# A vision tower with two routed expert layers: barriers between its stages replaced by single waits, and first-stage orders moved on VectorE and GpSimd

### What does this kernel compute?

```python
h = tok(x)                                    # patches of 3*28*28 = 2352 values @ W (128) + b, class token in front, * pos_embed
                                              # 64 images x 65 tokens x 128
# layer 0: gated recurrence over the 64 images, then a mixture of experts
n  = layernorm(h)
z, g = split(n @ W_in.T + b_in);  g = sigmoid(g)
s_t  = (g*A)_t * s_(t-1) + (B*z)_t            # lax.scan over the first axis
h = h + layernorm(n + s @ W_out.T + b_out) * gamma + beta
t = layernorm(h)
top2 of t @ router_w.T + router_b (8 experts), weights = softmax(top2)
h = h + sum over the two experts of weight * (silu(h1)*h2) @ fc2_e.T + fc2_b_e,  h1, h2 = split(t @ fc1_e.T + fc1_b_e)
# layer 1: masked attention with 8 heads, then a block with attention and a mixture of experts
h = h + attn(layernorm(h))
t = layernorm(x + attn2(x)) * ln1_g + ln1_b,  x = layernorm(h)
h = h + max(softmax(t @ gate_W + gate_b)) * (gelu(t @ W1_e + b1_e) @ W2_e + b2_e),  e = argmax
```

### Which lines change?

The three barriers and the semaphore behind them are taken out; each engine goes from stage to stage by the waits of single tensors that the stages have already. The ring of expert weights (up_w) moves to the end of the shared buffer (arena). The tails (rows of padding behind each expert's rows) are written as soon as the places of the tails are known, under a semaphore of their own, and the bounds on the loaded register value are dropped. In the first stage, the 12 operations that choose the experts of group i-3 no longer stand between the operations of the recurrence on VectorE but ahead of the judging of the norm; on GpSimd, three scatters stand ahead of the first power of the norm (before: five), seven between the first and the second (before: the sum with the output bias; five scatters stood at the end of the step), and the two sums with rows stand at the end.

```diff
--- before.py
+++ after.py
@@ -48,6 +48,7 @@
 HALF = GI // 2 * S
 CAP = B * S + ET
 ROW = 2 * D + 2
+UPN = 4 * D + 4
 R_W, R_ID = 2 * D, 2 * D + 1
 CHOOSE = (12, 6)
 SETTLE = 5
@@ -185,7 +186,7 @@
         assert at <= 2 * (KF + 1) * 512
 
         at = 0
-        up_w, at = carve(at, 128, (RING, 4 * D + 4))
+        up_w = carve(2 * (KF + 1) * 512 - RING * UPN, 128, (RING, UPN))[0]
         rows_in, at = carve(at, ET, (RING, ROW))
         rowsT, at = carve(at, D, (2, ET))
         silu_h, at = carve(at, 128, (2, 2 * ET))
@@ -251,9 +252,9 @@
         s_regions = sem("regions_empty_again")
         s_second = [sem(f"second_rows_scattered{k}") for k in range(2)]
         s_tails = sem("tails_written")
+        s_tail_rows = sem("tail_places_ready")
         s_scattered = sem("rows_scattered")
         s_experts = sem("expert_constants_loaded")
-        phase_done = sem("phase_done")
         loads = []
 
         def load(dst, src):
@@ -634,6 +635,11 @@
                                       ps[0:TP, 6, 256:256 + T * E].rearrange("p (t e) -> p t e", e=E),
                                       route_b[:, 0:1, :].broadcast_to([TP, T, E]), ALU.add)\
                        .then_inc(q["logit_ready"], 1)
+                if has3:
+                    stand(dve, q["logit_ready"], i - 2)
+                    for k in range(CHOOSE[0]):
+                        choose(dve, 0, i - 3, k)
+                    weigh(i - 3)
                 if has2:
                     g = i - 2
                     judge(dve, g)
@@ -651,47 +657,28 @@
                     dve.tensor_tensor(ht, y[:, :, :], hb[:, :, :], ALU.add).then_inc(q["h_ready"], 1)
                     stand(dve, q["h_ready"], g + 1)
                     norm_stats(dve, n_out, ht, 2 * g + 2)
-                if has3:
-                    stand(dve, q["logit_ready"], i - 2)
                 if has1:
                     g = i - 1
                     dve.wait_ge(q["zg_mm"], g + 1)
                     after(dve, q["scanned"], g)
-                    choosing = iter(range(CHOOSE[0]) if has3 else ())
-
-                    def choose_next(n=1):
-                        for _, k in zip(range(n), choosing):
-                            choose(dve, 0, i - 3, k)
-
-                    choose_next()
                     dve.tensor_copy(bz[:, :, 0], states[:, :, GI])
                     dve.tensor_scalar(bz[:, :, 1:GI + 1].rearrange("p s (k b) -> p k b s", k=2),
                                       ps[:, 2:4, 0:HALF].rearrange("p k (b s) -> p k b s", s=S),
                                       cols[:, C_BZ:C_BZ + 1], cols[:, C_B:C_B + 1], ALU.add, ALU.mult)
-                    choose_next()
                     dve.wait_ge(q["gate_ready"], g + 1)
                     dve.tensor_scalar(ga[:, :, 1:GI + 1].rearrange("p s b -> p b s"),
                                       gate[:, :].rearrange("p (b s) -> p b s", s=S), cols[:, C_A:C_A + 1], None,
                                       ALU.mult).then_inc(q["bz_ready"], 1)
-                    choose_next()
                     dve.wait_ge(q["bz_ready"], g + 1)
                     after(dve, q["state_ready"], g)
                     dve.tensor_tensor_scan(states[:, :, :].rearrange("p s b -> p (s b)"),
                                            ga[:, :, :].rearrange("p s b -> p (s b)"),
                                            bz[:, :, :].rearrange("p s b -> p (s b)"), 0.0, ALU.mult, ALU.add)\
                        .then_inc(q["scanned"], 1)
-                    choose_next()
                     if has(i, 0, G):
                         read_patches(i, par)
-                    choose_next(CHOOSE[0])
-                    if has3:
-                        weigh(i - 3)
                 elif has(i, 0, G):
                     read_patches(i, par)
-                elif has3:
-                    for k in range(CHOOSE[0]):
-                        choose(dve, 0, i - 3, k)
-                    weigh(i - 3)
                 if has2:
                     g = i - 2
                     norm_apply(dve, n_out, xf, h_tok[:, bass.ts(g, T), :], 2 * g + 2).then_inc(q["xf_ready"], 1)
@@ -717,19 +704,16 @@
                     g = i - 4
                     pool.wait_ge(q["xfT_kept"], g + 1)
                     pool.wait_ge(q["weight_ready"], g + 1)
-                    scatter(pool, 0, g, 0)
                     after(pool, s_second[g % 2], 16 * T * (g // 2))
                     pool.tensor_copy(second[:, g % 2, :, D + 1], row_ids[:, 1, bass.ts(g, T)])\
                         .then_inc(q["second_ids"], 1)
+                    scatter(pool, 0, g, 0, 0, 3)
                 if has(i, 2, G + 2):
                     norm_spread(pool, n_out, 2 * (i - 2) + 1, eps_shrunk2)
-                if has(i, 1, G + 1):
-                    g = i - 1
-
-                    pool.wait_ge(q["norm_ready"], g + 1)
-                    after(pool, q["out_read"], g)
-                    pool.tensor_tensor(xb[:, :, :], xn[:, 0], rows[:, R_BOUT:R_BOUT + 1, :].broadcast_to([TP, T, D]),
-                                       ALU.add).then_inc(q["xb_ready"], 1)
+                if has(i, 4, G + 4):
+                    scatter(pool, 0, i - 4, 0, 3, T)
+                    pool.wait_ge(q["second_ids"], i - 3)
+                    scatter(pool, 0, i - 4, 1)
                 if has(i, 2, G + 2):
                     norm_spread(pool, n_out, 2 * (i - 2) + 2)
                 if has(i, 1, G + 1):
@@ -738,10 +722,10 @@
                     pool.tensor_tensor(hb[:, :, :], h_tok[:, bass.ts(g, T), :],
                                        rows[:, R_BETA:R_BETA + 1, :].broadcast_to([TP, T, D]),
                                        ALU.add).then_inc(q["hb_ready"], 1)
-
-                if has(i, 4, G + 4):
-                    pool.wait_ge(q["second_ids"], i - 3)
-                    scatter(pool, 0, i - 4, 1)
+                    pool.wait_ge(q["norm_ready"], g + 1)
+                    after(pool, q["out_read"], g)
+                    pool.tensor_tensor(xb[:, :, :], xn[:, 0], rows[:, R_BOUT:R_BOUT + 1, :].broadcast_to([TP, T, D]),
+                                       ALU.add).then_inc(q["xb_ready"], 1)
 
             pool.tensor_copy(rowbuf[:, :, R_ID], row_ids[:, 0, :]).then_inc(q["ids_ready"], 1)
             pool.wait_ge(q["ids_ready"], 1)
@@ -819,11 +803,11 @@
                     ins = dve.tensor_copy(slot[:, 0:K, ts], place[:, 0:K, ts])
             ins.then_inc(q["settled"], 1)
 
-        def scatter(pool, layer, g, k):
+        def scatter(pool, layer, g, k, first=0, end=T):
 
 
             pool.wait_ge(rs[layer]["settled"], SETTLE * (g + 1))
-            for t in range(g * T, (g + 1) * T):
+            for t in range(g * T + first, g * T + end):
                 if layer:
                     row = rowbuf[:, t, :]
                 else:
@@ -846,7 +830,7 @@
                 dve.wait_ge(q["step"], count[0])
 
             dve.wait_ge(q["settled"], SETTLE * G)
-            dve.tensor_copy(tail_row[:, :], next_row[0:1, :])
+            dve.tensor_copy(tail_row[:, :], next_row[0:1, :]).then_inc(s_tail_rows, 1)
             then(dve.tensor_tensor(re[4], next_row[:, :], regions[:, :], ALU.subtract))
 
             then(dve.tensor_scalar(counted_i[:, 0, :], re[4], float(ET - 1), None, ALU.add))
@@ -874,10 +858,10 @@
 
         def write_tails(act, layer):
 
-            act.wait_ge(s_tiles, layer + 1)
+            act.wait_ge(s_tail_rows, layer + 1)
             width = ROW if layer else D + 2
             for e in range(E):
-                row = act.value_load(tail_row[0:1, e:e + 1], min_val=e * CAP, max_val=e * CAP + B * S)
+                row = act.value_load(tail_row[0:1, e:e + 1])
                 act.dma_start(d[f"slots{layer}"][bass.ds(row, ET), :], tails[:, layer, ROW - width:ROW]).then_inc(s_tails, 16)
 
 
@@ -1636,11 +1620,6 @@
                     pool.wait_ge(q["weight_ready"], i - 3 - G)
                     scatter(pool, 1, i - 4 - G, 0)
 
-        def barrier(eng, number):
-
-            eng.drain().then_inc(phase_done, 1)
-            eng.wait_ge(phase_done, 5 * number)
-
         block = ctx.enter_context(nc.Block())
 
         @block.sync
@@ -1648,14 +1627,11 @@
             p1_sync(sp)
             sp.dma_start(down_w[:, :, 0:UNITS[0], :], d["down0"]).then_inc(s_experts, 16)
             sp.dma_start(bias2[:, :, :], d["bias2_0"]).then_inc(s_experts, 16)
-            barrier(sp, 1)
             experts_sync(sp, 0)
             all_results(sp, 0)
-            barrier(sp, 2)
             attention_sync(sp)
             sp.dma_start(down_w[:, :, :, :], d["down1"]).then_inc(s_experts, 16)
             sp.dma_start(bias2[:, :, :], d["bias2_1"]).then_inc(s_experts, 16)
-            barrier(sp, 3)
             experts_sync(sp, 1)
             all_results(sp, 1)
 
@@ -1663,13 +1639,10 @@
         def _(pe):
             pe.wait_ge(s_made, 8)
             p1_tensor(pe)
-            barrier(pe, 1)
             pe.wait_ge(s_tiles, 1)
```

(11 more changed lines are left out.)

### Where does the old version spend its time?

One profiled execution on the slowest core, in us unless ns is written; L12 is line 12 of the kernel. 1 busy time (PEld: TensorE's weight loads), 2 busy tenths in 40 slices (PEclk: granted clock), 3 DMA queues, 4 the chain that ended last, 5 costly groups with the idle time before them and its releaser, 6 DMA issues. The chain is left out here.

```text
span 948.9 us, 22686 instructions
## 1 busy us (share of the span) xinstructions
PE 719.6 (76%) x7296; PEld 532.8 (56%) x7297; DVE 599.6 (63%) x2121; ACT 381.9 (40%) x1039; POOL 383.6 (40%) x405
## 2 busy tenths in 40 slices
PE   5999988873200999993588898888888898408997
PEld 2445545543200888883255666566666666308996
DVE  0179789888630667674567676667888857513453
ACT  0112212212110455451476667676665553004553
POOL 0213476666671455553112111121334535742444
PEclk9999989985555999997699999999999987557999
DMA  9955556200023788872211300000000001157882
GB/s 369 368 203 204 215 227 240 67 19 18 25 63 114 189 230 219 223 220 53 61 47 24 135 2 2 2 2 3 3 3 25 25 16 34 41 156 195 227 223 77
DMA packets 58921, 108.47 MB, mean 114 GB/s; under 512 B 10003, under 2 KB 36035, under 8 KB 55627
## 3 DMA queue, kind: packets, MB, share of 16 engines
q1 hardware_dynamic: 46224, 86.67, 29.1%
q0 software_dynamic: 8064, 15.99, 5.4%
q10 hardware_dynamic: 4539, 4.60, 1.6%
HBM read 89.66 MB, written 17.55 MB: 113 GB/s over the span
## 5 line engine op out<-in xcount | busy, mean ns | idle before, releaser
L448 PE MATMUL ps<-arena,wp 128*128 128x512 f32 (+1 forms) x304 | 143.4, 616 | 11.5 <-DMA wp<-in_wp 11.5
L319 POOL TENSOR_SCALAR spread<-mv 104x5 f32<-104x5 f32 x40 | 9.7, 242 | 309.2 <-DVE mv L306 309.0
L976 PE MATMUL ps<-arena 128*128 128x128 f32 x896 | 123.5, 282 | 0.2 <-ACT arena L1008 0.2
L976 PEld LDWEIGHTS ps<-arena 128*128 128x128 f32 x896 | 112.0, 196 | 2.0 <-issue 1.0
L954 POOL DMA_INDIRECT results<-arena,row_of x72 | 69.6, 967 | 81.1 <-DVE arena L1055 80.8
L984 PE MATMUL ps<-down_w,arena 128*128 x608 | 96.6, 293 | 7.0 <-issue 3.1
L448 PEld LDWEIGHTS ps<-arena,wp 128*128 128x128 f32 (+1 forms) x304 | 57.1, 197 | 74.0 <-issue 69.6
L831 POOL DMA_INDIRECT slots<-rowbuf,slot x80 | 83.0, 1037 | 28.6 <-issue 20.1
L984 PEld LDWEIGHTS ps<-down_w,arena 128*128 128x128 f32 x608 | 77.6, 192 | 16.9 <-issue 14.3
L967 PE MATMUL ps<-ident,arena 128*128 128x128 f32 x112 | 31.8, 286 | 67.5 <-DMA arena<-slots 66.6
L1039 DVE SCALAR_TENSOR_TENSOR arena<-ps,arena 128x128 f32<-128x128 f32 x144 | 43.9, 347 | 51.4 <-ACT arena L1014 49.8
(11 more groups left out here) (196 smaller groups left out, 1505.8 us busy)
## 6 DMA issues: line engine op xcount, KB each, us to landing
arena<-in_xa SPq DMA_DIRECT2D x24, 1536.0 KB, 9.2
arena<-in_up SPq DMA_DIRECT2D x112, 258.0 KB
arena<-slots SPq DMA_DIRECT2D x40, 129.0 KB
arena<-slots SPq DMA_DIRECT2D x72, 65.0 KB
arena<-results SPq DMA_DIRECT2D x16, 260.0 KB
down_w<-in_down SPq DMA_DIRECT2D x1, 2048.0 KB, 9.6
slots<-rowbuf,slot POOLq DMA_INDIRECT x80
wp<-in_wp ACTq DMA_DIRECT2D x3, 384.0 KB, 17.4
```

What stands on the lines that cost most here:

```text
L448: last = pe.matmul(ps[:, par, :], wp[0:rows_n, c, :], xs[0:rows_n, par, c, :], start=(c == 0), stop=(c == KF))
L976: last = pe.matmul(ps[:, bank + r % 2, at * ET:(at + 1) * ET], up_w[:, r, f * D:(f + 1) * D], rowsT[:, r % 2, :], start=True, stop=True)
```

### How long did it take before?

| | |
|---|---|
| time, three runs | 948.6, 952.45, 960.03 us; median 952.45 us |
| the profiled execution | 950.64 us, span 948.9 us |
| PE, DVE, ACT, POOL busy | 719.6, 599.6, 381.9, 383.6 us |
| first stage, one step (150 to 177 us): PE, DVE, POOL busy | 23.59, 22.63, 18.49 of 27 us |
| steps behind the last patches (204 to 265 us): PE, DVE, POOL busy | 21.4, 46.2, 41.8 of 61 us |
| 265 to 306 us: PE, DVE, POOL busy | 0.65, 6.58, 18.77 of 41 us |
| 451 to 466 us: PE, DVE, POOL busy | 5.51, 7.61, 4.30 of 15 us |
| 820 to 858 us: PE, DVE, POOL busy | 6.69, 11.50, 18.10 of 38 us |

### What was expected?

Bound by three stage handovers with TensorE idle, and by VectorE in the first stage; 12 + 8 + 4 + 6 + 3 = 33 us off 952.45 gives 919, plus 2 us: 921 us, 8 in 10 between 909 and 935.

### Did it help?

Faster: a run takes 3.4% less time than it did.

The changed kernel takes 919.62 us (median of four runs, 916.61 to 928.27), the kernel before 952.52 us beside it (948.6 to 960.03): the ratio is 0.966, with a 95% interval of 0.957 to 0.975. The forecast was 921 us, in a range of 909 to 935.

What follows compares the result with a forecast made beforehand.

Steps and rivals of the forecast that it cites:

- First handover: Passage to the first experts: TensorE starts near 294 instead of 306.4, without drain, barrier and weight fetches between; 12 us less.
- Second handover: From last result scatter (439.1) to reads of the results (446.0): without the drain they start 2 us after it; 4 us less.
- Third handover: Passage to the second experts: last scatter at 842.7, TensorE at 849 instead of 857.5 by the first passage's sum; 8 us less.
- 2 us in the sum for this effect: Added because 2 MB of weights move while rows are scattered and row fetches queue behind them; 2 us more.
- Steps of the first stage: Expert ranking fills VectorE's wait for GpSimd, three scatters instead of five precede the first power; 1.5 us in four steps, 6 us.
- Behind the last patches: Steps after the last patches, bound by small orders and successive 1.3 us scatters: GpSimd fills idle time with scatters; 3 us less.
- The forecast's case for a slower kernel: Seven scatters between GpSimd's powers: eight steps grow 3 us, weights delay scatters 10 us a handover; 963 us; over 1% slower 0.02.

### Why was the prediction right, and where its reasons were wrong?

The main cause of the gain is that the handovers between the stages became shorter: with both engines' old orders in the first stage and only the new handovers the kernel took 932.0 us, 21 of the 33 us. Their largest piece is that the first expert weights now move while rows are still being scattered. With the weights fetched only after the rows had landed, and no barrier, the kernel took 931.7 us instead of 919.6; in the trace this put back 8.2 us at the first experts and 4.9 at the second, 13.1 us. The other 12 us come from the new orders of the first stage, GpSimd's above all.

- **First handover, 12 us forecast, 12.6 measured.** The forecast had the weights already there, then 2 us for the last scatter to land and 2.8 us for the row fetch. That holds: the row fetches are issued 2.4 us after the end of the last scatter, and TensorE starts 2.1 us later. Of the 12.6 us, 4.4 are drain and barrier, 8.2 the fetches.
- **Second handover, 4 us forecast, 4.7 measured.** The forecast had the reads of the results start 2 us after the last result scatter; they start 1.3 us after it, before the change 6.0.
- **Third handover, 8 us forecast, 6.3 measured.** The term was mis-sized in one step, the landing of the last scatter: put at 2 us behind the scatter's end, it kept the row fetches back for 5.2 us (5.76 us from issue to landing) while 2 MB of weights moved. With only two weight blocks fetched early this was 2.2 us (2.76 from issue), and TensorE started 4.5 us after the last scatter instead of 7.6. The miss is larger than the two totals show: the forecast's own addends give 9.0 us, which it rounded down to 8. The forecast had put 2 us in the sum for this effect, at no place in particular; it cost about 3 us, all at this handover. The fetches start 12 us before the last scatter ends at the first experts, where nothing was late, and 7 us before it here.
- **Steps of the first stage, 6 us forecast, 7.3 measured, by another mechanism.** (The last read of patches came 7.3 us earlier; from the first read to the last, the loop became 8.4 us shorter.) The two "powers" are GpSimd's: each gives one norm of the group its factor, and VectorE can go on only with it, after the first one with the small judging operation (`in_range`). The forecast had the choice of experts fill the time in which VectorE waited for GpSimd, with three scatters instead of five ahead of the first power. Neither step carried the gain. With VectorE's new order alone the loop took 173.7 us, before 173.9: filling a wait gained nothing while the result waited for came no earlier; on top of GpSimd's new order it brought 2.3 us. With five scatters ahead of the first power instead of three the loop took 164.3 us, the changed kernel 165.5. What carried the gain (6.1 of 8.4 us, with GpSimd's new order alone) is a loop through both engines: first power, judging on VectorE, second power, sum, five scatters at the end of the step, next step's first power. With the old order GpSimd stood idle for 5.4 us in each full step between its two powers, with those five scatters still ahead of it. Moved into that hole, they no longer delay the next step. The sum with the output bias, which slowed the judging operation from 0.16 to 1.51 us, left that place too; how much of the gain is its own stays open.
- **Behind the last patches, 3 us forecast, 3.1 measured.** With VectorE's new order alone the stretch from the last read of patches to the last scatter stayed at 82.4 us, with GpSimd's alone it fell to 79.0; the scatters fill GpSimd's idle time, as forecast.
- **The forecast's case for a slower kernel**, each step 3 us longer since seven scatters between the powers delay the second one: VectorE does wait for it now, but only 2.2 us in three steps, and the step still became shorter.
- **The end of the program, nothing forecast, 3.8 us lost.** The sum had no term for it. GpSimd's closing drain took 4.5 us with the three barriers and 8.3 us without them, in every one of seven profiles, so a part of what the barriers cost was moved to the end.

That the total came within 1.4 us of the forecast therefore owes something to errors that cancel. The forecast had 1.7 us too much at the third handover and left out the 3.8 us at the end; it had 1.3 us too little in the steps, 1.3 too little at the other two handovers, and 2 us added; and 3.0 us of the difference between the medians lie in no stretch that the profiles show.

### What carries over to other kernels?

At a barrier, look at what is issued only behind it: eight weight fetches in front of the first row fetch cost more here (13.1 us) than drain and barrier themselves (5.8 us at the same two places). Count the end of the program too: of what the barriers' drains cost, 3.8 us came back in the closing one. Fetch what doesn't depend on the last result while that result is still being written, but only as much as the first tiles need: with eight blocks in flight the scatter that ends the stage landed 3 us later than with two. Where two engines wait for each other in every step, moving work into the wait of the one behind gained nothing by itself; move the work that stands behind the other engine's own wait into that wait.

### What did the runs show of the hardware?

**The granted clock moved the attentions by 12 us, whatever the idle time around them.** Eight profiles of unchanged attention code took from 384 to 396 us from TensorE's first operation to the last scatter. Windows of the kernel before, of the one with VectorE's old order and GpSimd's new one, and of the one with two early weight blocks (stretch, length, busy time of each engine, clock):

```profile
458.00:844.00 386.00, 311.68 (x4984) 225.67 (x4984) 273.51 (x878) 221.23 (x561) 125.14 (x126) 0.89 0.10 29
```

```profile
432.00:816.00 384.00, 308.92 (x4984) 224.19 (x4984) 271.73 (x878) 222.70 (x563) 125.17 (x126) 0.90 0.11 32
```

```profile
430.00:826.00 396.00, 321.31 (x4984) 234.80 (x4984) 271.45 (x878) 222.96 (x563) 125.16 (x126) 0.87 0.11 30
```

(The busy times are those of TensorE, its weight loads, VectorE, ScalarE and GpSimd; the third number from the end is the mean granted clock, 1 being full speed.) VectorE and ScalarE are busy for the same time in all of them within 1%; TensorE's busy time and the length go with the mean granted clock. So do all eight: 0.90 in the two shortest (384 and 385 us), 0.87 in the longest. The middle one has short handovers like the last, so the shorter idle time isn't what lowers the clock. Why the clock differs between executions isn't shown. A single execution of this kernel can't show a difference under 1%.

**A small VectorE operation took nine times its time beside a GpSimd sum.** The judging operation of the first stage (`in_range`) on 104x5 elements, with two inputs, takes 0.16 us alone and 1.51 us when it starts with GpSimd's 1.52 us sum. In the changed kernel the collision has moved to the last normalization:

```profile
149.71 1.45 POOL L722 TENSOR_TENSOR hb<-rowbuf,rows 104x640 f32<-104x640 f32 x1
149.76 3.74 DVE L334 TENSOR_SCALAR xf<-rowbuf,mv,rstd 104x128 f32<-104x128 f32 x5 [0.71 <-POOL rstd L325]
151.12 1.53 POOL L727 TENSOR_TENSOR xb<-xn,rows 104x640 f32<-104x640 f32 x1
...
166.08 1.37 DVE L334 TENSOR_SCALAR xf<-y,mv,kept 104x128 f32<-104x128 f32 x5
```

Five operations of the same shape take 1.37 us where GpSimd only issues scatters and 3.74 us beside the two sums. The Trainium skill, page "SBUF — State Buffer", section "SBUF: two separate sides", describes a pair of ports that both engines share and that one holds for a whole instruction; an operation of 0.16 us that ends with the other engine's sum agrees with it.

**The drain of GpSimd isn't a constant.** From the end of the last scatter to the next stage's first fetch passed 7.3 us at the first experts before the change and 4.3 us at the second; without drain and barrier, 2.2 and 2.5 us. The four GpSimd drains of the kernel before end 6.6, 5.9, 3.7 and 3.3 us after the last scatter, with 80, 72, 40 and 40 scatters since the drain before; the only drain of the changed kernel ends 7.1 us after it, with all 232 behind it. The time grows with the number of scatters, but not in proportion, and no run changed that number alone, so this cause is argued and not shown.
